# A second PSUM bank for the auxiliary steps of the convolution's attention, maxima two slots sooner, norms spread, the last part reordered

**Profiler page.** One profiled execution on the slowest core, in us unless ns is written; L12 is line 12 of the kernel. 1 busy time (PEld: TensorE's weight loads), 2 busy tenths in 40 slices (PEclk: granted clock), 3 DMA queues, 4 the chain that ended last, 5 costly groups with the idle time before them and its releaser, 6 DMA issues.

```text
span 596.6 us, 16647 instructions
## 1 busy us (share of the span) xinstructions
PE 504.8 (85%) x6781; PEld 329.4 (55%) x6781; DVE 410.2 (69%) x937; ACT 434.7 (73%) x835; POOL 415.1 (70%) x404
## 2 busy tenths in 40 slices
PE   3787777788999799989999998799999979884794
PEld 1255554455666476665766765566675656652241
DVE  6667857677886567777677677866767886207477
ACT  2378666477588588878888887687988868881873
POOL 3756736377689679898788797796879779890003
PEclk9589979999899899999999999999999999997798
DMA  8100000000000000000000000000000000000001
GB/s 243 40 2 3 1 16 4 1 4 1 2 3 2 19 2 3 2 2 20 3 2 2 3 2 19 3 2 2 2 1 3 3 2 2 2 2 1 0 1 70
DMA packets 3579, 7.44 MB, mean 12 GB/s; under 512 B 1168, under 2 KB 1456, under 8 KB 3376
## 3 DMA queue, kind: packets, MB, share of 16 engines
q1 hardware_dynamic: 3056, 5.34, 3.2%
q10 hardware_dynamic: 448, 1.05, 0.5%
HBM read 4.22 MB, written 1.05 MB: 9 GB/s over the span
## 4 chain that ended last, share of the span: by engine, by line
PE 52%; DVE 30%; POOL 8%; ACT 5%; issue 4%; DMA 1%; SPq 0%; DVEq 0%; POOLq 0%; ACTq 0%
DVE attn_partial_max L826 11%; PE bank L498 9%; PE bank L527 7%; PE bank L458 7%; POOL probs_low L1141 6%; DVE conv_partial_max L820 4%; PE bank L531 4%; PE bank L683 3%; PE bank L416 3%; ACT probs_high L710 3%; PE bank L417 3%; PE bank L483 3%; PE bank L535 2%; PE bank L533 2%; PE bank L432 2%
## 5 line engine op out<-in xcount | busy, mean ns | idle before, releaser
L1141 POOL TENSOR_TENSOR probs_low<-probs,probs_high 128x512 f16<-128x512 f32 x288 | 327.6, 1158 | 109.0 <-ACT probs_high L710 108.5
L706 ACT ACTIVATE probs<-bank 128x512 f32<-128x512 f32 x352 | 214.6, 610 | 87.3 <-PE bank L498 67.5
L826 DVE TENSOR_REDUCE attn_partial_max<-bank 128x1 f32<-128x512 f32 (+2 forms) x288 | 185.2, 685 | 92.8 <-PE bank L458 92.1
L710 ACT ACTIVATE probs_high<-bank 128x512 f16<-128x512 f32 x288 | 175.8, 611 | 0.0
L531 PEld LDWEIGHTS bank<-values_high,probs_high 128*128 128x128 f16 x1152 | 106.1, 99 | 64.6 <-issue 41.0
L531 PE MATMUL bank<-values_high,probs_high 128*128 128x65 f16 x1152 | 129.3, 197 | 7.0 <-DVE scaled_outputs L903 4.7
L533 PE MATMUL bank<-values_low,probs_high 128*128 128x64 f16 x1152 | 128.1, 194 | 0.0
L535 PE MATMUL bank<-values_high,probs_low 128*128 128x65 f16 x1152 | 127.6, 194 | 0.0
L533 PEld LDWEIGHTS bank<-values_low,probs_high 128*128 128x128 f16 x1152 | 107.2, 99 | 4.5 <-issue 0.6
L535 PEld LDWEIGHTS bank<-values_high,probs_low 128*128 128x128 f16 x1152 | 107.4, 98 | 0.0
L527 PE MATMUL bank<-values,probs 128*128 128x65 f32 x512 | 72.6, 280 | 0.0
(11 more groups left out here) (166 smaller groups left out, 731.3 us busy)
## 6 DMA issues: line engine op xcount, KB each, us to landing
x_channels<-in_x_cm SPq DMA_DIRECT2D x6, 256.0 KB, 7.6
tokens<-in_x_tm SPq DMA_DIRECT2D x1, 1024.0 KB, 10.3
out<-ln_channels SPq DMA_DIRECT2D x4, 256.0 KB, 2.0
attn_weights<-in_attn_w ACTq DMA_DIRECT2D x1, 512.0 KB, 7.8
attn_keys_split<-attn_keys_high SPq DMA_DIRECT2D x4, 128.0 KB, 2.3
attn_keys_split<-attn_keys_low SPq DMA_DIRECT2D x4, 128.0 KB, 2.4
queries_high<-minus_max_rows SPq DMA_DIRECT2D x32, 2.0 KB
x_channels<-in_x_cm ACTq DMA_DIRECT2D x2, 128.0 KB, 3.2
```

The source lines that it names most:

```text
L706: ins = nc.scalar.activation(e32[:, i % E_RING, :], o[:], ACT.Exp, scale=scale)
L710: ins = nc.scalar.activation(p_hi[:, i % P_RING, :], o[:], ACT.Exp, scale=scale)
L826: nc.vector.reduce_max(dst, o[:].rearrange("p (n w) -> p n w", n=n), AX).then_inc(s_prep_used, 1)
L1141: nc.gpsimd.tensor_tensor(out=p_lo[:, i % P_RING, :], in0=e32[:, i % E_RING, :], in1=p_hi[:, i % P_RING, :], op=ALU.subtract).then_inc(s_r ...
```

**Old kernel.**

| | before |
|---|---|
| median of 3 runs | 602.24 us (598.67 to 605.15) |
| the profiled execution, its time and its span | 598.45 us, 596.6 us |
| mean granted TensorE clock | 0.955 |
| PE busy | 504.8 us (85%) |
| DVE, ACT, POOL busy | 410.2, 434.7, 415.1 us |

**Reference program.**

```python
# x: (4, 64, 32, 32) = (batch, channels, height, width); 1024 tokens of 64 channels per image
# conv stage (one head, inner width 32)
att = softmax(einsum('bmi,bmj->bij', wk @ xf, wq @ xf), axis=2)
x = x + wo @ einsum('bij,bmj->bmi', att, wv @ xf)
# attention stage (8 heads of 64, causal), on tokens t (4, 1024, 64)
t = t + attention(layernorm(t))          # scores / 8, causal mask, softmax, @ v, @ Wo
# recurrent stage
Wx = batchnorm(layernorm(t) @ W.T)       # mean and variance over all 4096 tokens
y = 0
for s in range(1024):                    # along the tokens, with y of (4, 64)
    y = sigmoid(Wx[:, s] + y @ V.T); ys[:, s] = y
x = t + ys
```

**Patch.**

- In the convolution's stage (slots below 64) every second auxiliary step writes to OT[1] in place of AUX and waits for the step before the last only; that stage's output halves then all use OT[0], each waiting until the half before is scaled, and the item that opens a half comes one slot later. The scaled outputs have four buffers in SBUF in place of two.
- In the causal stage the queries and the maxima of the next pair of heads come two slots sooner.
- The first layer norm of images 1 to 3 was made of blocks of 24 statistics on VectorE; now image 1 is a group of its own, one tile per slot, and images 2 and 3 follow, one tile in two slots. GpSimd writes the normalized tokens once and copies them. Key and norm slots move.
- The recurrence has five fp32 sweeps in place of six.
- Of the last image's second norm the first half is made within the slots (346 to 351) and no longer after them; VectorE adds the last half to the tokens itself and normalizes it by tile; transposes, copies and the product with W go by half banks; the transposes of the tokens for the output move behind the product, two of the four staying in PSUM until the output's sum.

```diff
-ST_RING, MX_RING, P_RING, E_RING, Q_RING = 3, 2, 10, 10, 3
+ST_RING, MX_RING, P_RING, E_RING, Q_RING, S_RING = 3, 2, 10, 10, 3, 4
...
 HALF_SWEEPS = 5
-FULL_SWEEPS = 6
+FULL_SWEEPS = 5
 RESIDUAL_LIMIT = 2.0 ** -19
...
+TWO_BANKS_BEFORE = 64
...
 CONV_PREP = list(range(-12, 4))
-ATTN_PREP = [-22 + 2 * (k // 2) for k in range(2 * ATTN_ITEMS)]
-ATTN_PREP_1 = [-21 + 2 * (k // 2) for k in range(2 * ATTN_ITEMS)]
+ATTN_PREP = [-24 + 2 * (k // 2) for k in range(2 * ATTN_ITEMS)]
+ATTN_PREP_1 = [-23 + 2 * (k // 2) for k in range(2 * ATTN_ITEMS)]
...
-QUERY_SLOTS, QUERY_SLOTS_1 = (-30, -26), (-25, -23)
+QUERY_SLOTS, QUERY_SLOTS_1 = (-32, -28), (-27, -25)
...
-LN1_GROUPS = ((0, 1), (1, B))
-LN1_SLOT = (22, 71)
-LN1_STEPS = 5
-LN1_PACE = (1, 4)
-LN1_APPLY_SLOT = (27, 92, 148, 220)
-KEY_SLOTS = ((32, 34), (100, 104), (154, 158), (226, 230))
+
+LN1_GROUPS = ((0, 1), (1, 2), (2, B))
+LN1_SLOT, LN1_PACE = (22, 66, 96), (0, 1, 2)
+LN1_STEP_SLOTS = ((24, 25, 26), (75, 77, 79), (129, 131, 133))
+LN1_APPLY_SLOT = (27, 81, 148, 220)
+KEY_SLOTS = ((32, 34), (88, 92), (154, 160), (226, 232))
 MATRIX_SLOTS = (8, 10, 24, 26)
-LN3_SLOT = (143, 215, 287)
-LN3_PAIR_SLOT = 233
-LN3_THIRD_SLOT = 305
-LN3_TRANSPOSE_SLOTS, WX_SLOTS, TOKEN_SLOTS = (248, 256), (252, 262), (266, 270)
+LN3_SLOT = (147, 219, 291)
+LN3_PAIR_SLOT = 237
+LN3_THIRD_SLOT = 309
+LN3_TRANSPOSE_SLOTS, WX_SLOTS = (250, 256), (254, 262)
+
+LAST_STATS_SLOT = 346
...
 
 def turn_slot(i):
 
-    return LAG + (i if unit_of(i) < B else i // 2 * 2)
+    if unit_of(i) < B:
+        return LAG + i + (i > 0 and i % NT == 0)
+    return LAG + i // 2 * 2
 
...
-        LN_BANKS = {2: MX[0], 3: MX[1]}
-        WX_BANKS = {2: ST[1], 3: ST[2]}
-        T2_BANKS = {2: ST[0], 3: AUX}
-        BN_BANK = OT[0]
+        LN_BANKS, WX_BANKS, BN_BANK = (MX[0], OT[1]), (ST[2], AUX), OT[0]
         V_BANKS = [MX[0], MX[1], OT[1], OT[0]]
-        FLAG_BANK, SEQ_BANK = ST[0], ST[1]
+
+        T2_BANKS = [ST[0], ST[1], OT[1], MX[1]]
+        FLAG_BANK, SEQ_BANK = MX[0], MX[1]
...
 
+        def aux_bank(m):
+            return OT[1] if m < TWO_BANK_STEPS and m % 2 else AUX
+
+        def output_bank(half):
+            return OT[0] if half < B * NC else OT[half % 2]
...
                         OPENED.add(half)
-                        if half >= 2:
+                        if half == B * NC + 1:
+                            nc.tensor.wait_ge(s_aux_used, TWO_BANK_STEPS)
+                        elif 1 <= half <= B * NC:
+                            nc.tensor.wait_ge(s_scaled, half)
+                        elif half:
                             nc.tensor.wait_ge(s_scaled, half - 1)
-                    cols, dst = slice((at + k) * P, (at + k + 1) * P), OT[half % 2][:, t * PO:t * PO + PO]
+                    cols, dst = slice((at + k) * P, (at + k + 1) * P), output_bank(half)[:, t * PO:t * PO + PO]
                     if whole(item):
                         ins = nc.tensor.matmul(dst, e32[:, item % E_RING, cols], v32[v % 2][:, j, r, :],
                                                start=opens, stop=True, skip_group_check=True)
...
@@ -551,26 +576,29 @@
 
         def pe_aux(m):
             _, _, what, k = AUXES[m]
-            if m:
+            bank = aux_bank(m)
+            if m >= TWO_BANK_STEPS:
                 nc.tensor.wait_ge(s_aux_used, m)
+            elif m > 1:
+                nc.tensor.wait_ge(s_aux_used, m - 1)
             if what == "conv_matrix":
...
@@ -653,19 +679,30 @@
                     pe_scores(g)
 
             pe.wait_ge(s_l3t, 2)
-            for k in (2, 3):
-                pe.wait_ge(s_l3, k + 1)
-                pe_transposes(LN_BANKS[k], xh3, k).then_inc(s_tr, 1)
-                if k == 2:
-                    pe_transposes(T2_BANKS[2], tok, 2).then_inc(s_t2, 1)
-                pe.wait_ge(s_trc, k - 1)
-                nc.tensor.matmul(WX_BANKS[k][:], ffn_w[:, 0, :], xh3T[:, k * CW:(k + 1) * CW],
+            pe.wait_ge(s_l3, 3)
+            pe_transposes(MX[1], xh3, 2).then_inc(s_tr, 1)
+            pe.wait_ge(s_trc, 1)
+            nc.tensor.matmul(ST[0][:], ffn_w[:, 0, :], xh3T[:, 2 * CW:3 * CW], start=True, stop=True).then_inc(s_wxp, 1)
+            for t in range(TPC):
+                pe.wait_ge(s_l3, 4 + t)
+                ins = pe_transpose(LN_BANKS[t // 2], xh3, 3, t)
+                if t % 2:
+                    ins.then_inc(s_tr, 1)
+            pe.wait_ge(s_aux_used, len(AUXES))
+            for h in range(2):
+                pe.wait_ge(s_trc, h + 2)
+                nc.tensor.matmul(WX_BANKS[h][:, 0:HW], ffn_w[:, 0, :], xh3T[:, 3 * CW + h * HW:3 * CW + (h + 1) * HW],
                                  start=True, stop=True).then_inc(s_wxp, 1)
+            for k in (3, 2):
+                pe_transposes(T2_BANKS[k], tok, k).then_inc(s_t2, 1)
             pe.wait_ge(s_bn1, 1)
             nc.tensor.matmul(BN_BANK[:, 0:2], cst[:, K_AVG:K_AVG + P], bmv[:], start=True, stop=True) \
                 .then_inc(s_bn2, 1)
-            pe_transposes(T2_BANKS[3], tok, 3).then_inc(s_t2, 1)
+            pe.wait_ge(s_wxc, 1)
+            for k in range(2):
...
         def act_aux(m):
...
@@ -773,18 +809,24 @@
                     act_item(i)
 
             nc.scalar.activation(act_table[:], cst[:, 0:1], ACT.Sigmoid)
-            for k in (2, 3):
-                act.wait_ge(s_tr, k - 1)
-                nc.scalar.activation(xh3T[:, k * CW:(k + 1) * CW], LN_BANKS[k][:], ACT.Copy).then_inc(s_trc, 1)
-            for k in (2, 3):
-                act.wait_ge(s_t2, k - 1)
-                nc.scalar.activation(t2T[:, k * CW:(k + 1) * CW], T2_BANKS[k][:], ACT.Copy).then_inc(s_t2c, 1)
+            act.wait_ge(s_tr, 1)
+            nc.scalar.activation(xh3T[:, 2 * CW:3 * CW], MX[1][:], ACT.Copy).then_inc(s_trc, 1)
+            act.wait_ge(s_wxp, 1)
+            nc.scalar.activation(wx_raw[:, 2 * CW:3 * CW], ST[0][:], ACT.Copy).then_inc(s_wxc, 1)
+            for h in range(2):
+                act.wait_ge(s_tr, h + 2)
...
+            i = half % S_RING
...
+                ins = nc.vector.bn_aggr(mv1[:, b * NT + t, :], stats[:, b * NT + t, :])
+            link(ins)
+
         def dve_ln1(group, step):
             b0, b1 = LN1_GROUPS[group]
             cols = slice(b0 * NT, b1 * NT)
             if step == 0:
-                nc.vector.wait_ge(s_added, b1 * NC)
-                for b in range(b0, b1):
-                    for t in range(NT):
-                        ins = nc.vector.bn_stats(stats[:, b * NT + t, :],
-                                                 tok[:, (t * B + b) * C:(t * B + b + 1) * C])
-                link(ins)
-            elif step == 1:
-                for t in range(b0 * NT, b1 * NT):
-                    ins = nc.vector.bn_aggr(mv1[:, t, :], stats[:, t, :])
-                link(ins)
                 link(nc.vector.tensor_scalar_add(var1[:, cols], mv1[:, cols, 1:2].rearrange("p t c -> p (t c)"),
                                                  LN_EPS))
-            else:
-                if step == 2:
-                    dve_rsqrt_start(rstd1[:, cols], var1[:, cols])
-                dve_newton(rstd1[:, cols], var1[:, cols], nwt1[:, cols], s_rstd1 if step == 4 else None)
+                dve_rsqrt_start(rstd1[:, cols], var1[:, cols])
+            dve_newton(rstd1[:, cols], var1[:, cols], nwt1[:, cols], s_rstd1 if step == 2 else None)
 
         def dve_ln3_tile(b, t, first):
             if first:
@@ -963,10 +1004,15 @@
             return x, y, mean, scale
 
         def dve_norms(g):
-            for group in range(len(LN1_GROUPS)):
-                step, off = divmod(g - LN1_SLOT[group], LN1_PACE[group])
-                if off == 0 and 0 <= step < LN1_STEPS:
-                    dve_ln1(group, step)
+            for group, (b0, b1) in enumerate(LN1_GROUPS):
+                tiles = [(b, t) for b in range(b0, b1) for t in range(NT)]
+                if g == LN1_SLOT[group]:
+                    nc.vector.wait_ge(s_added, b1 * NC)
+                now = [tile for n, tile in enumerate(tiles) if g == LN1_SLOT[group] + n * LN1_PACE[group]]
+                if now:
+                    dve_ln1_tiles(now)
+                if g in LN1_STEP_SLOTS[group]:
+                    dve_ln1(group, LN1_STEP_SLOTS[group].index(g))
             for b in range(B - 1):
                 t, odd = divmod(g - LN3_SLOT[b], 2)
...
                 if g - slot in (0, 2, 4, 6):
                     ln3_rstd((g - slot) // 2, b0, b1, ready=s_rstd3)
-
-        def last_batch(c):
-
-            nc.vector.wait_ge(s_added, half_of(UNITS - 1, c, 1) + 1)
+            if g == LAST_STATS_SLOT:
+                nc.vector.wait_ge(s_added, half_of(UNITS - 1, 0, 1) + 1)
+                last_stats(0)
+            if 0 < g - LAST_STATS_SLOT <= 4:
+                ln3_rstd(g - LAST_STATS_SLOT - 1, B - 1, B, 0, TPC)
+            if g == LAST_STATS_SLOT + 5:
...
                 dve_norms(g)
 
-            nc.vector.tensor_copy(v16[:], ffn_w[:, 1, :])
-            last_batch(0)
```

(107 more changed lines are left out.)

90 lines of the change are left out of this document (52 added, 38 removed).

**Effect.** Run time went down by 3.5%.

The changed kernel takes 580.18 us, median of four runs (579.23 to 581.47), against 601.11 us of the kernel before on the same chip (598.67 to 605.15): ratio 0.965, 95% interval 0.959 to 0.971. The forecast was 587 us. Ratios leave out executions more than 1.5% slower than the fastest of the same kernel and medians do not, so a ratio can say less than two medians do.

The account below looks back on a forecast made before the run. TensorE was taken to pace both attention stages, then one dependent chain to the end. Terms of -3.3, -4.1, -1, -4 and -3 us sum to -15.4 us, from 602.24 to about 587 us; range 579 to 594 us.

Parts of the forecast that it names:

- The bank: Convolution's stage: TensorE's waits for the one auxiliary bank shrink, gaining 7 us of gaps; net -4 us after the output bank's cost.
- What the single output bank takes back: Convolution's stage: seven openings of a half wait for the scaling just before, mostly covered by the extra slot; 2 to 3 us.
- The maxima two slots sooner: Causal stage: more lead removes most of 6.0 us of transpose waits, part reappearing as waits for GpSimd or ScalarE; -3 us.
- One full sweep less: Chain at the end: six full sweeps' fp32 products take 19.93 us, 3.3 us a sweep, and one goes; -3.3 us.
- Half of the last norm moved into the slots: End: first half uses VectorE's idle time in the slots, so the second need not queue behind it; -4.1 us.
- Pipelining by half banks: End: transposes, copies and product pipelined by half banks, with VectorE's own addition in place of GpSimd's; about -1 us.
- The loop over the tokens: After five full sweeps: last change above the limit, loop over 1,024 tokens adds at least 686 us; called unlikely.

**Why the prediction was right in its total, and where its terms were off.**

The forecast was 587 us (579 to 594), a gain of 15.4 us; measured are 580.2 us and 20.9 us. The direction and the range held, the range near its lower edge. The main cause of the measured outcome is the second PSUM bank for the small steps of the convolution's stage: put alone on the kernel before it gave 588.1 us, some 10 us less by the ratio (interval 5 to 16), and taken out of the changed kernel it cost 11.2 us (580.2 to 591.4 us). Taken out one by one, bank, earlier maxima and moved norm cost 11.2, 4.4 and 2.6 us, and the sweep's products took 3.4; the sum is 21.6 us beside the 20.9 measured. The total fell within the range because the range was wider than the miss at the bank, not because that term was right.

1. **The bank, forecast at a net 4 us: the step that was mis-sized.** It was taken as 7 us of TensorE's listed waits for the bank, less 2 to 3 us that the single output bank would take back. Net, the bank brought 8.0 to 8.7 us by the traces and 11.2 us by the medians, more than the listed waits alone; the amount taken back no run isolates.
   - The waits were only the visible part. While TensorE stood before the bank it also idled, and it stayed at its lower clock: granted 0.50, 1.2 GHz, in all of 16 to 32 us before. With the bank alone on the kernel before the clock rose inside 20 to 24 us, and the first output was scaled at 38.95 us instead of 45.25. With one bank and unused products on TensorE in the first 18 slots, which held the clock at 1.00, the changed kernel took 586.8 us instead of 591.4. So of the 11.2 us that undoing the bank cost, by the medians 4.6 came back by the clock and 6.6 did not; by the traces 3.0 and 5.7 of 8.7. The part that did not lies behind the first output: from there to the first of the causal stage the two kernels with one bank took 107.80 and 108.60 us, the one with two 102.88, at no higher clock (0.97 and 0.97 against 0.93). That the clock is set by how busy TensorE has lately been is what the Trainium skill says too (TensorE: Matmul & The Clock Gate, "What's actually happening"). The trace agrees: with the unused products TensorE was busy 6.91 us in 8 to 16 us instead of 5.43, and in 16 to 24 us its clock was 1.00 instead of 0.50.
   - What the single output bank takes back is inside the net figures. TensorE's listed waits for the scaling in 30 to 150 us are 2.2 us in the changed kernel, 1.2 us with one auxiliary bank and two output banks again, and 0.5 us before, so the forecast 2 to 3 us may have been too much but are not refuted. Without the extra slot for the item that opens a half the kernel took 583.4 us, 3.3 us more by the medians with ranges that overlap, and those waits were 3.5 us instead of 2.2.
2. **The maxima two slots sooner, forecast at 3 us: right mechanism, somewhat small.** With the queries and maxima put back to their old slots, keys and second norm with them, the kernel took 4.4 us more (584.6 us), the causal stage between two fixed outputs 375.1 us instead of 370.35, and TensorE waited 9.0 us for row maxima in 200 to 500 us where the changed kernel shows none. Part came back as a wait for ScalarE, as forecast (4.3 us before, 9.8 us after), part as a wait for VectorE's partial maxima (0.6 and 4.4 us). The forecast did not name two waits for the scaling of outputs, 4.1 us together, which stand in the traces of the kernel before and of the one with late maxima and not in the changed kernel's. The stage gained 3.8 us.
3. **One full sweep less, forecast at 3.3 us: right.** The products of the full sweeps take 16.49 us instead of 19.93.
4. **Half of the last norm moved into the slots, forecast at 4.1 us: right order of size, for a reason that only half held.** Put back after the slots it cost 2.6 us by the medians and 3.9 us by the traces. It was assumed that the slots have idle time of VectorE for free. They had not: when moved into the slots, five small steps took 1.08 to 1.17 us each instead of 0.17 us while GpSimd was busy, and VectorE came to the last scalings late: the last one starts 14.3 us after the last but two instead of 13.1 us. The way from that scaling to the batch norm's last factor, 12.7 us instead of 15.4, made up for it, so that 1.6 us were gained by then against the kernel before, and 1.8 us against the norm put back. The other 2.1 of the 3.9 us came in the first sweeps, 12.1 us from that factor to the full sweeps instead of 14.2, where the clock was up sooner than with the norm put back (0.83 against 0.66 in 540 to 550 us). The forecast had no such term; that the trace's 3.9 us come near its 4.1 is luck.
5. **Pipelining by half banks, about 1 us.** No run isolates it. Up to the batch norm's last factor no gain shows: with the half norm put back after the slots and all else kept, the way to it from the last scaled output but two took 28.7 us, in the kernel before 28.6 us. The stretch behind the full sweeps, where two of the transposed token blocks stay in PSUM, is 0.9 us shorter in the trace.
6. **The loop over the tokens,** named as the way to slower, did not run: five full sweeps left the last change under the limit.

The terms from the traces: 6.2 us to the first output of the causal stage, 3.8 in it, 7.1 behind it, together 17.0. The medians differ by 20.9. The forecast put nothing at the spread first norm, and no run isolates it; with late maxima the causal stage took 375.1 us with it and 375.4 us without. Single executions differ by stretches at the lower clock in the first 150 us: the changed kernel's profiled execution was its slowest and ran at a mean of 0.70 in 110 to 120 us, the kernel before at 1.00 there.

**What to carry to other kernels.**

When TensorE, which works its queue in order, waits for a bank, the listed waits can be less than what the bank costs (here 7 us listed, 8 to 11 us gained): look at the granted clock of the same stretch, since filling the gaps may also bring the clock up, and unused products added to it help to tell the two apart. A bank that alternates with another only to hide a short scaling can be one to give away: here the waits for the scaling rose from 0.5 to 2.2 us, against some 10 us gained. Work put into "idle" time of VectorE beside a busy GpSimd must be priced by how long such steps take there, and a chain of tiny steps pays each time.

**What the runs showed of the hardware.**

- Added, unused work on TensorE made a kernel faster: two fp16 products of 256 columns in each of 18 slots, 591.4 to 586.8 us by the medians, 588.3 to 585.3 us between the profiled executions, granted clock 0.50 to 1.00 in 16 to 24 us. The busy time of 16 to 24 us was much the same, 5.38 and 5.17 us; at the higher level it held 30 products, the unused ones included, instead of 13. In 8 to 16 us, inside which the clock fell without them, TensorE was busy 6.91 us with them and 5.43 us without.
- A VectorE step of 128x4 elements with fp32 operands in SBUF took 0.17 us alone and 1.08 to 1.17 us beside GpSimd's subtractions of 1.16 us; five in a row did so, the same five in the four variants that also have this norm in the slots, and the next took 0.17 us when GpSimd had ended. The four steps of statistics just before took their usual 0.21 us. The Trainium skill (SBUF — State Buffer, "Who interferes with whom") has GpSimd and VectorE share one pair of ports under an exclusive lock, for VectorE's steps with two SBUF inputs or in a two-port mode; the trace agrees, each step lasting about one GpSimd instruction.
- Once past 150 us the causal stage repeats closely: 370.1 to 370.4 us between its first scaled output and its last but three in the five kernels whose maxima come early, 374.1 to 375.4 us in the three whose maxima come late.
